# The text embedding of a fused image and text kernel: gathers and normalisation moved into the last Fourier pass, one operation per half step

**Profiler page.** How to read it: one execution, slowest core, us unless ns; L and a number is a source line. 1 busy time by engine, 2 the same in 40 slices (tenths; PEclk the granted TensorE clock), 3 DMA queues, 4 the chain that set the end, 5 groups by cost and what they waited for, 6 DMA issues and landing times. The chain is left out here.

```text
span 3286.9 us, 189731 instructions
## 1 busy us (share of the span) xinstructions
PE 2995.3 (91%) x80318; PEld 2039.6 (62%) x80318; DVE 2300.1 (70%) x3829; ACT 2144.4 (65%) x3516; POOL 2115.6 (64%) x1147
## 2 busy tenths in 40 slices
PE   7997999997899999799999689999999969999998
PEld 5665777776677777577777433343343326777776
DVE  6665888884788887588888444444444427999996
ACT  4664677774577776477777267777777754566554
POOL 3663899993799997499999234444444425666663
PEclk9998999999899999899999899999999988999998
DMA  4664555554455554455555411111111111000000
GB/s 152 196 210 158 168 175 173 178 175 148 139 176 174 177 175 137 149 183 172 173 181 166 130 50 55 57 57 54 57 57 54 47 28 38 14 13 13 13 13 9
DMA packets 215402, 369.16 MB, mean 112 GB/s; under 512 B 116050, under 2 KB 133266, under 8 KB 215010
## 3 DMA queue, kind: packets, MB, share of 16 engines
q1 hardware_dynamic: 203602, 353.37, 34.3%
q10 hardware_dynamic: 7920, 10.03, 1.0%
q0 software_dynamic: 3744, 3.84, 0.9%
HBM read 209.43 MB, written 157.71 MB: 112 GB/s over the span
## 5 line engine op out<-in xcount | busy, mean ns | idle before, releaser
L1469 POOL TENSOR_TENSOR rstd<-var,mhalf 128x16 f32<-128x16 f32 x512 | 1524.6, 2992 | 711.8 <-DVE var L1226 706.5
L1226 DVE TENSOR_REDUCE var<-sq 128x16 f32<-128x528 f32 x384 | 403.6, 1052 | 87.1 <-ACT sq L892 87.1
L1240 DVE TENSOR_TENSOR zt<-ps,rstd 128x512 f32<-128x512 f32 x512 | 345.2, 684 | 78.8 <-POOL rstd L1469 72.4
L610 PEld LDWEIGHTS ps<-d,hp 128*32 128x32 f32 x24576 | 293.2, 111 | 145.4 <-ACT hp L904 98.4
L610 PE MATMUL ps<-d,hp 128*32 128x48 f32 x24576 | 346.5, 209 | 36.9 <-ACT hp L904 16.2
L540 PEld LDWEIGHTS ps<-cwl,hc 64*64 64x64 f32 x16384 | 272.6, 139 | 137.2 <-issue 131.0
L523 PE MATMUL ps<-zb,ex 48*128 48x512 f32 x1024 | 299.4, 660 | 50.8 <-issue 21.0
L551 PEld LDWEIGHTS ps<-dyi,gt 64*48 64x48 f32 x16384 | 230.5, 124 | 157.9 <-issue 146.0
L1062 ACT ACTIVATE a<-ps,fc1b 128x1024 f32<-128x1024 f32 x256 | 271.1, 1110 | 77.3 <-PE ps L809 77.3
L540 PE MATMUL ps<-cwl,hc 64*64 64x64 f32 x16384 | 308.3, 226 | 0.0
L933 ACT COPY asb<-ps 128x384 f32<-128x384 f32 x384 | 191.4, 498 | 178.8 <-PE ps L610 178.8
(11 more groups left out here) (198 smaller groups left out, 5064.7 us busy)
## 6 DMA issues: line engine op xcount, KB each, us to landing
h_scratch<-ho SPq DMA_DIRECT2D x256, 512.0 KB
hc<-h_scratch SPq DMA_DIRECT2D x256, 512.0 KB, 4.2
wsb<-in_w SPq DMA_DIRECT2D x64, 288.0 KB
gin<-g_scratch SPq DMA_DIRECT2D x252, 72.0 KB
gin<-g_scratch SPq DMA_DIRECT2D x504, 36.0 KB
g_scratch<-hp SPq DMA_DIRECT2D x32, 192.0 KB, 5.0
g_scratch<-hp ACTq DMA_DIRECT2D x32, 192.0 KB, 4.6
tokens<-wsb SPq DMA_DIRECT2D x256, 4.0 KB
```

The source lines that it names most:

```text
L610: last = nc.tensor.matmul(a_ps[row:row + 32, 2 * TRIG * k:2 * TRIG * k + 2 * TRIG], hp[b][:, u, 8 * j + k].rearrange("p v r -> p (v r)"), ...
L1226: nc.vector.tensor_reduce(dst, src, axis=AX.X, op=ALU.add).then_inc(var_ready, 1)
L1240: nc.vector.tensor_tensor(by_px(zt[h][:, u]), by_px(main_ps(s, h, u)), scale, ALU.mult).then_inc(norm_ready, 1)
L1469: nc.gpsimd.tensor_tensor(rstd[u][:], var[u][:], mhalf[:], ALU.pow).then_inc(rstd_ready, 1)
```

**Timings so far.**

| what | before |
|---|---|
| median of the runs | 3289.55 us |
| profiled execution, its own time | 3288.67 us |
| its span | 3286.9 us |
| TensorE matmul busy, whole span | 2995.3 us (91%) |
| VectorE / GpSimd busy, whole span | 2300.1 us (70%) / 2115.6 us (64%) |
| TensorE busy in 0 to 83, 83 to 165, 165 to 247 us (stem) | 60.45, 79.91, 82.00 us |
| last pass, 2200 to 2700 us: TensorE, VectorE, GpSimd busy | 459.56, 210.98, 218.99 us |
| the same stretch: granted TensorE clock, DMA share | 0.99, 0.17 |
| one gather on GpSimd: busy, and from one to the next | 0.95 us, 1.25 us |

**Task.**

```python
def _L0_txt_ref(state, token_emb, instr_emb, arg_emb, gamma, beta):
    instr, args = _positions(state)          # running count, distance to the last start
    embedded = token_emb[state] + instr_emb[instr] + arg_emb[args]
    mean = jnp.mean(embedded, axis=-1, keepdims=True)
    var = jnp.mean(jnp.square(embedded - mean), axis=-1, keepdims=True)
    normed = (embedded - mean) * jax.lax.rsqrt(var + EPS)
    return normed * gamma + beta
...
h = _L0_tok_ref(x, ...)
h = jnp.concatenate([h, _L0_txt_ref(x_txt, ...)], axis=1)
h = h + _L0_attn_ref(_layernorm(h, axis=-1), ...)
h = h + _L0_ffn_ref(_layernorm(h, axis=-1), ...)
```

**Modification.** The 117 gathers leave the stem. GpSimd issues three at the start of each half step of the last pass, from couple 0 into couple 9, ahead of that half step's two powers. The second and third tables' rows go into parts of the weight tile `wsb`, which is free after the fourth mixing. The sums, the centring, the squares and the normalisation move into couples 10 to 12 of the last pass, at the end of a VectorE half step: nine operations over all 39 rows, in nine half steps (the division and the addition of epsilon on 39 numbers share one with the operation before them). The programs of VectorE and GpSimd are written out around these couples in place of one loop over couples 2 to 14. `TEXT` is 11.

```diff
-GATHERS = 8
+GATHERS = 3
+TEXT = 3 * ((TXT + 1) // 2) // (4 * GATHERS) + 2
...
+        rows = [emb] + [wsb[:, 32 + 39 * n:32 + 39 * n + TH].rearrange("p m s c -> p m (s c)") for n in range(2)]
...
+            def text_part(n):
...
+                per_row = lambda: tstat[:].unsqueeze(2).to_broadcast(wide)
                 if n == 0:
+                    dve.wait_ge(gathered, 16 * 3 * TH)
+                elif n == 9:
                     dve.wait_ge(trstd_ready, 1)
...
+                else:
+                    dve.wait_ge(tnorm, n if n < 9 else n - 1)
+                if n in (0, 1):
+                    last = v.tensor_tensor(emb[:], emb[:], rows[1 + n], ALU.add)
                 if n == 2:
...
+                    last = v.tensor_reduce(tstat[:], emb[:], axis=AX.X, op=ALU.add)
+                if n == 3:
+                    last = v.tensor_scalar(tstat[:], tstat[:], 1.0 / 64, None, ALU.mult)
+                if n == 4:
+                    last = v.tensor_tensor(emb[:], emb[:], per_row(), ALU.subtract)
+                if n == 5:
+                    last = v.tensor_tensor(rows[1], emb[:], emb[:], ALU.mult)
+                if n == 6:
+                    last = v.tensor_reduce(tstat[:], rows[1], axis=AX.X, op=ALU.add)
+                if n == 7:
+                    last = v.tensor_scalar(tstat[:], tstat[:], 1.0 / 64, EPS, ALU.mult, ALU.add)
+                if n == 9:
+                    last = v.tensor_tensor(emb[:], emb[:], per_row(), ALU.mult)
+                if n == 10:
+                    last = v.tensor_tensor(emb[:], emb[:], txt_gb[:, 0:1, :].to_broadcast(wide), ALU.mult)
+                if n == 11:
+                    last = v.tensor_tensor(emb[:], emb[:], txt_gb[:, 1:2, :].to_broadcast(wide), ALU.add)
+                last.then_inc(tnorm, 1)
...
-                    if isinstance(i, int) and i == 1 and p == 0:
-                        text_end(h)
-                    if isinstance(i, int) and i == 1 and p == 1 and h == 0:
-                        text_end(2)
-                each_step(dve, step, 2, 2)
+                    if isinstance(i, int) and TEXT - 2 < i < TEXT + 1:
+                        n = 4 * (i - TEXT + 1) + 2 * p + h
+                        for part in ((0,), (1,), (2, 3), (4,), (5,), (6, 7), (), (9,))[n] if n < 8 else ():
+                            text_part(part)
+                    if isinstance(i, int) and i == TEXT + 1 and p == 0:
+                        text_part(10 + h)
...
-            text_sum()
...
-            text_squares()
...
+            def last_pass(s):
+
+                def step(i, p, h):
+                    if isinstance(i, int):
+                        gather(GATHERS * (4 * i + 2 * p + h))
+                    for u in range(2):
+                        rstds(s, 2 * i + p, h, u)
+                    if isinstance(i, int) and i == TEXT and p == 1 and h == 0:
+                        pool.wait_ge(tnorm, TNORM - 3)
+                        nc.gpsimd.tensor_tensor(tstat[:], tstat[:], tmhalf[:], ALU.pow).then_inc(trstd_ready, 1)
...
             def stem():
 
                 for i in range(COUPLES):
                     w_centre(STEM, i)
-                    if i == 1:
-                        pool.wait_ge(idx_ready, 6)
-                    if i > 0:
-                        gather(GATHERS * (i - 1), min(GATHERS, 3 * TH - GATHERS * (i - 1)))
```

More of the change, by code:

```diff
@@ L277, in token_network @@
         CONSTS = 20
-        TNORM = 16
+        TNORM = 11
         NCONST = 16 * len(loads)
@@ L1171, in text_end @@
+                if n in (0, 1):
+                    last = v.tensor_tensor(emb[:], emb[:], rows[1 + n], ALU.add)
                 if n == 2:
-                    dve.wait_ge(tnorm, TNORM - 1)
-                    v.tensor_tensor(emb[:], emb[:], txt_gb[:, 1:2, :].to_broadcast(wide), ALU.add).then_inc(tnorm, 1)
+                    last = v.tensor_reduce(tstat[:], emb[:], axis=AX.X, op=ALU.add)
+                if n == 3:
+                    last = v.tensor_scalar(tstat[:], tstat[:], 1.0 / 64, None, ALU.mult)
@@ L1411, in step @@
                         z_copy_last(1 - p, *nxt, 1)
-                    if isinstance(i, int) and i == 1 and p == 0:
-                        text_end(h)
-                    if isinstance(i, int) and i == 1 and p == 1 and h == 0:
-                        text_end(2)
-                each_step(dve, step, 2, 2)
+                    if isinstance(i, int) and TEXT - 2 < i < TEXT + 1:
[4 more added lines that the diff above has]
+                        text_part(10 + h)
+                for i in range(2):
+                    couple(step, i, 2)
+                with dve.Fori(2, TEXT - 1) as i:
+                    couple(step, i, 2)
+                for i in range(TEXT - 1, COUPLES):
+                    couple(step, i, 2)
+                couple(step, COUPLES, 2, 2)
             def out_copy(g, h, b):
@@ L1486, in w_centre, with run_pass @@
                                         ALU.mult).then_inc(w_cent, 1)
-            def run_pass(s, final=False):
+            def run_pass(s):
                 def step(i, p, h):
@@ L1492, in step @@
                             rstds(s, 2 * i + p, h, u)
-                        if p == 0 and h == 1 and not final:
+                        if p == 0 and h == 1:
                             w_centre(s, i)
                 each_step(pool, step, 0, 2)
+            def last_pass(s):
[7 more added lines that the diff above has]
+                        nc.gpsimd.tensor_tensor(tstat[:], tstat[:], tmhalf[:], ALU.pow).then_inc(trstd_ready, 1)
+                for i in range(TEXT + 1):
+                    couple(step, i, 2)
+                with pool.Fori(TEXT + 1, COUPLES) as i:
+                    couple(step, i, 2)
             def stem():
@@ L1500, in stem, with gather @@
                     w_centre(STEM, i)
-                    if i == 1:
-                        pool.wait_ge(idx_ready, 6)
-                    if i > 0:
-                        gather(GATHERS * (i - 1), min(GATHERS, 3 * TH - GATHERS * (i - 1)))
[L1506 to L1510, removed]
+            def gather(first):
+                for k, c in [divmod(n, TH) for n in range(first, min(first + GATHERS, 3 * TH))]:
                     nc.gpsimd.indirect_dma_start(
-                        out=dst, out_offset=None, in_=t[("token_emb", "instr_emb", "arg_emb")[k]],
+                        out=rows[k][:, c, :], out_offset=None, in_=t[("token_emb", "instr_emb", "arg_emb")[k]],
                         in_offset=bass.IndirectOffsetOnAxis(ap=idx[:, k, c:c + 1], axis=0)).then_inc(gathered, 16)
@@ L1518, in _ @@
                 run_pass(s)
-            pool.wait_ge(tnorm, TNORM - 3)
-            nc.gpsimd.tensor_tensor(tstat[:], tstat[:], tmhalf[:], ALU.pow).then_inc(trstd_ready, 1)
-            run_pass(LAYERS, final=True)
+            pool.wait_ge(idx_ready, 6)
+            pool.wait_ge(mix_ready, KY // 2 * LAYERS)
+            waits_apart(pool, passed)
+            last_pass(LAYERS)
 BLK = TOK // 3
```

**Forecast.** The prediction took TensorE and VectorE as locked together in the last pass: six more text operations cost 15.4 to 22.1 us, less a little from the stem, taken as 18.5 us. That gave 3308 us, range 3299 to 3316 us.

**After the run.** Run time went up by 0.67%.

The changed kernel took 3314.80 us in the median of ten runs (3306.16 to 3319.78) against 3290.94 us before (ten runs): ratio 1.0067, with a 95% interval from 1.0052 to 1.0082. That is 23.9 us slower. The profiled execution took 3314.81 us, its span is 3313.0 us.

A forecast was written before the change was run, and what follows sets the result against it.

The forecast's parts named there:

- the price of one: Last pass, text operation between copy and normalisation: 2.57 to 3.69 us each, so six more make 15.4 to 22.1 us.
- The low end: Last pass: TensorE idles 2.57 us before its widening for one text operation; six more make 15.4 us.
- the high end: Last pass: a half step with a text operation takes 3.69 us more than the plain one; six more make 22.1 us.
- The stem: Stem: TensorE busy through nearly all of each stretch after 83 us, so 117 gathers leaving GpSimd give back 0 to 2 us.
- The gathers in the last pass: Last pass: three gathers need 3.8 us of GpSimd and fit into the 6.37 us it idles in each half step.
- The sums in front of layer 1: Ahead of layer 1: removed sums stand beside the path; they ended before VectorE waited 1.37 us for TensorE anyway.
- the squares ahead of the last pass: Ahead of the last pass: removed squares stand beside the path; after them VectorE waited 2.61 us for a transfer.
- The strongest way to the other side: Stem ends some 10 us earlier and six operations cost only 2 us each: 3292 us, no change; chance within 0.3% 0.13.

**Why the prediction was right.**

The forecast was slower, 3308 us with a range from 3299 to 3316 us. Measured were 3314.80 us, 23.9 us above the kernel before (ratio 1.0067, interval 1.0052 to 1.0082). The direction and the mechanism held; the net price was sized too low, 18.5 us against 23.9 us.

**The main cause: nine text operations of 2.75 us stood at the one place of VectorE's half step where TensorE waits for what comes next.** They were put between the copy of the token spectra and the normalisation that TensorE's next widening (the matmuls `ps<-zb,ex`) waits for. With the same work moved behind the normalisations, the kernel took 3280.59 us, 34.2 us less than the changed kernel, and the eleven half steps of the last pass from the first of them on took 135.27 us instead of 170.74 us. With the operations cut to one of 39 rows at the old place, it took 3276.64 us. Both are faster than the kernel before, so neither the gathers, nor the written-out programs, nor 2.75 us more work on VectorE as such made the change slower.

**What one operation costs.** The forecast took the price of one between 2.57 us (the idle time of TensorE that one row showed) and 3.69 us (three half steps with such an operation against a plain one), and counted six more operations, less a little for the stem, as 18.5 us. Measured: the nine lengthened their eleven half steps by 170.74 - 135.49 = 35.3 us, 3.92 us each. The three that went away gave back 11.0 us, 3.67 us each: the five half steps around them took 71.93 us before, and 60.92 us in a kernel with neither text operations nor gathers there. The net is 24.3 us instead of 18.5; this is the term that was mis-sized. The two ends were not two readings of one price. The low end is the direct idle time alone; the high end also held the slower matmuls, since in the stretch that it was read from the granted clock of two half steps was 0.90 and 0.88. So the high end was the right one, and for the nine even that was low.

**Why 3.92 and not 2.6 us.** TensorE's idle time in front of the widening was 23.1 us in nine waits, and that is the direct part. The other 12 us go with the granted clock: it fell during or right after six of the nine stops and was 0.81 to 0.90 in six of the eleven half steps, and TensorE was busy 12.3 us longer there with the same matmuls (140.4 against 128.1 us). Right after a stop of 2.54 us the same widening took 2.08 us instead of 1.13 us, at a granted clock of 0.50, which is the level of 1.2 GHz. With operations on 20 of the 39 rows, 1.48 us long, TensorE idled 11.7 us in nine waits, the clock was 1.00 in every half step, and the eleven took 11.4 us more than with one row: the direct part alone. So halving the operation took away two thirds of its cost.
**The stem.** The forecast counted 0 to 2 us for gathers leaving GpSimd there. TensorE, idle for 2.1 us between 83 and 165 us before, was busy throughout in the changed kernel and in all four experiments, which share its stem. The first mixing began at 264.18 us instead of 267.52 us, but at 264.25 to 269.09 us in the four experiments. On the mean of the five that is 1.2 us earlier, within the forecast, and less than the spread between traces.

**The gathers in the last pass.** The forecast had them fit into GpSimd's idle time at no cost, 3.8 us in 6.37 us. They did fit: GpSimd still waited 2.9 us on average for VectorE ahead of its powers. Yet each half step with gathers took 0.08 us more, some 3 us in sum, and in a kernel without the gathers this was gone.

**The sums in front of layer 1 and the squares ahead of the last pass** had been off the path, as forecast. The time between the first mixing matmul and the first token-spectrum copy of layer 1 was 301.10 - 267.52 = 33.6 us with the sums and 297.2 - 264.18 = 33.0 us without. From the last copy of the fourth mixing's spectra to the first that waits for a transfer it was 1859.90 - 1850.93 = 9.0 us with the squares and 1860.17 - 1851.25 = 8.9 us without.

**The sum.** 35.3 us for the nine, less 11.0 us for the three, plus some 3 us for the gathers, less some 0.5 us elsewhere in the last pass, are the 26.8 us by which it grew. The last pass began at 1876.47 us against 1876.13 us, so nothing of an earlier first mixing was left by then, and what stands behind it took 1.0 us less. That makes the 26.1 us between the two profiled executions (3314.81 and 3288.67 us). The medians lie 23.9 us apart; the 2 us between are not traced to a stage. The strongest way to the other side, a stem 10 us shorter and operations at 2 us each, was wrong in both halves.

**What to carry to other kernels.**

An engine that is busy 40% of the time may still have no slack at a given place of its loop: look for which instruction the critical engine waits, and put extra work right behind that, into the wait that follows, not ahead of it. Moving nine operations by one place here was worth 34 us, more than the 23.9 us that the whole change had cost. And price a stop of TensorE with the slower matmuls after it, not with the idle time alone.

**What the runs showed of the hardware.**

- Stops of TensorE of 1.23 to 1.47 us, nine within eleven half steps, left the granted clock at 1.00. At six of nine stops of 2.50 to 2.75 us the clock fell to 0.50, which brought it to 0.81 to 0.90 over six of eleven half steps.
- The VectorE operation on float32 took 0.22, 1.48 and 2.75 us for 64, 1280 and 2496 elements per partition. The Trainium skill's "VectorE: DVE Perf Modes", section "The TRN2 errata — SBUF-src ops pay a fixed extra latency per instruction", gives (N+151)/0.96 ns for an addition of N elements per partition. An estimate by it is 224, 1491 and 2757 ns, so these runs agree within 4%.
- Three indirect gathers on GpSimd, each of one row on 128 partitions, slowed the half step around them by 0.08 us, though the waits of half steps 8 to 35 hold none for GpSimd, with gathers or without.
- In four kernels whose programs ahead of the last pass are the same, it began at 1873.4 to 1877.4 us; in a fifth, with one small VectorE operation more ahead of layer 1, at 1883.9 us.
